# Bilinear feature interaction on eight cores: all transposes of x first, one step buffer filled by two engines, and a TensorE loop over the steps of a chunk

## The chip, the cores and the metric

The kernel runs on all 8 cores of one Trainium2 chip. A core has TensorE (PE, matrix products), VectorE (DVE), ScalarE (ACT), GpSimd (POOL) and SyncE (SP), each with an instruction queue of its own; they meet through semaphores, and 16 DMA engines move data between HBM and the core's memory. The time is device microseconds of the slowest core, and a kernel's time is the median over its runs. A profiled execution has a span, from the first to the last instruction of its slowest core, and a time of its own, which is a little longer.

## What is computed

```python
NUM_FIELDS, EMBED_DIM = 32, 64                      # x: (2048, 32, 64), W: (496, 64, 64), float32
i_idx, j_idx = jnp.triu_indices(NUM_FIELDS, k=1)    # 496 pairs of fields, i < j
v_i, v_j = x[:, i_idx, :], x[:, j_idx, :]
y = jnp.einsum('bpd,pde->bpe', v_i, W) * v_j        # (2048, 496, 64)
```

Each pair of fields has its own 64 x 64 matrix. The first field of the pair goes through it, and the result is multiplied by the second field element by element.

## The kernel before

**Split.** A core takes 512 of the 2048 rows and 32 of the 64 output columns of every pair. Its rows are four tiles of 128 (`TILES`), its 32 fields are grouped in eight chunks (`CHUNKS`) of four: the two fields 2c, 2c+1 with many pairs and two from the other end with few. A chunk has 62 pairs, so 1984 output columns, whichever it is. A step is one chunk for one tile; there are 32 steps (`STEPS`), chunk by chunk, four tiles in each. A step writes 128 x 1984 numbers to one of the `stage` buffers and stores them with one DMA.

**TensorE.** A product needs the field transposed (64 embedding entries on the partitions, 128 rows as columns). `turn(p)` does this for two steps: it waits for x (first chunk only) and for a free bank, transposes four windows of two fields each (line 187) into one of two PSUM banks `turn_bank`, and ScalarE copies the bank to one of five buffers `xT` (line 169). `products(s, k)` does one of three units of a step. Each unit has up to two matrix products (line 203), one for each half of the 128 partitions (`half`), which hold different fields and run side by side in the two row halves of the array. Units 0 and 1 are the two parts of the fields with many pairs, unit 2 the fields with few. A unit writes to one of three `slot` buffers of two PSUM banks, in rotation, after the unit three places earlier is done on VectorE (`unit_done`, line 197). In the profile each product shows as two weight loads (PEld) and two MATMUL records. TensorE's stream is written out in full; the turn for the next two steps stands after unit 0 of an even step (line 219).

**VectorE** multiplies each unit from PSUM by the second fields in `x_sb` and writes to `stage`. Where both halves have as many pairs (one unit of each step), one op over both does it (line 243); otherwise one op for each half (line 252). It waits for both halves first (line 235), and for the store that used the stage buffer 16 steps earlier (line 230).

**ScalarE** does only the 16 copies of line 169, **GpSimd** only the identity matrix for the transposes.

**SyncE** issues all DMAs in this order: w of chunk 0, x of tile 0, w of chunk 1, x of tiles 1 to 3, w of chunks 2 to 7 in one (lines 125 to 135), then 32 stores (line 145). Ahead of store s it waits until store s - 2 has landed (`IN_FLIGHT`, line 143) and VectorE is through with step s (line 144).

Of the kernel before, what the change touches and what calls it, by code (L numbers as in the profile page):

```python
# [10 lines left out]
def bilinear_interaction_kernel(  # L11
# [27 lines left out]
    BANK = 512  # L39
    SLOTS = 3  # L40
    TURN_BANKS = 2
    XT_PAIRS = 5
    STAGES = 16
    IN_FLIGHT = 2
    FIRST_WS = 2
    W_COLS, CHUNK_COLS = w.shape[2], out.shape[2]
# [32 lines left out]

    UNITS = 3  # L80

    def halves_through(half, s, k):

        return sum(half == h for b in range(s + 1) for j in range(UNITS if b < s else k + 1)
                   for h, _, _, _ in unit_of(b // TILES, j))
# [8 lines left out]
    with ExitStack() as ctx:  # L94
# [3 lines left out]
        def sem(name):  # L98
# [1 line left out]

        x_sb = sb("x_sb", [ROWS, TILES, F, D])

        xT = [sb(f"xT{r}", [2 * D, 2, 2, ROWS]) for r in range(XT_PAIRS)]
        w_raw = sb("w_raw", [2 * D, CHUNKS, W_COLS])
        stage = sb("stage", [ROWS, STAGES, CHUNK_COLS])
        ident = sb("ident", [ROWS, ROWS])

        slot = [ctx.enter_context(nc.psum_tensor(f"slot{s}", [ROWS, 2 * BANK], fp32)) for s in range(SLOTS)]
        turn_bank = [ctx.enter_context(nc.psum_tensor(f"turn_bank{r}", [2 * D, 2, 2, ROWS], fp32))
                     for r in range(TURN_BANKS)]  # L110

        ident_zero = sem("ident_zero")
# [3 lines left out]
        rest_loaded = sem("rest_loaded")  # L116
        turned = sem("turned")
        xT_ready = sem("xT_ready")
        products_ready = [sem(f"products_ready{half}") for half in range(2)]
        unit_done = sem("unit_done")  # L120
        stored = [sem(f"stored{r}") for r in range(STAGES)]

        def sync_program(sp):
            def load_x(t):
                sp.dma_start(x_sb[:, t].rearrange("b f d -> b (f d)")[:, 0:X_COLS],  # L125
                             x_v[t, :, 0:X_COLS]).then_inc(x_loaded[t], 16)

            def load_w(c):
                sp.dma_start(w_raw[:, c, :], w[c, :, :]).then_inc(w_loaded[c], 16)  # L129

            for n in range(TILES):
                if n < FIRST_WS:
                    load_w(n)
                load_x(n)
            sp.dma_start(w_raw[:, FIRST_WS:CHUNKS, :],
                         w[FIRST_WS:CHUNKS, :, :].rearrange("c p n -> p c n")).then_inc(rest_loaded, 16)

            for s in range(STEPS):
                c, t = divmod(s, TILES)
                if s >= IN_FLIGHT:  # L140

                    f = s - IN_FLIGHT
                    sp.wait_ge(stored[f % STAGES], 16 * (f // STAGES + 1))
                sp.wait_ge(unit_done, UNITS * (s + 1))
                sp.dma_start(out_v[c, t, :, :], stage[:, s % STAGES, :]).then_inc(stored[s % STAGES], 16)


            for s in range(STEPS - IN_FLIGHT, STEPS):
                sp.wait_ge(stored[s % STAGES], 16 * (s // STAGES + 1))

        def gpsimd_program(pool):
# [3 lines left out]
            nc.gpsimd.affine_select(out=ident[:, :], in_=ident[:, :], compare_op=ALU.not_equal, fill=1.0,  # L155
                                    base=0, pattern=[[-1, ROWS]], channel_multiplier=1).then_inc(ident_ready, 1)

        def scalar_program(act):

            for p in range(STEPS // 2):  # L160
                act.wait_ge(turned, p + 1)
                if p >= XT_PAIRS:

                    for half in range(2):
                        last = 2 * (p - XT_PAIRS + (1 - half) * TILES // 2) + 1
                        act.wait_ge(products_ready[half], halves_through(half, last, UNITS - 1))
                turn, stacked = turn_bank[p % TURN_BANKS], xT[p % XT_PAIRS]

                nc.scalar.copy(stacked[:, :, :, :], turn[:, :, :, :]).then_inc(xT_ready, 1)  # L169

        def tensor_program(pe):

            pe.wait_ge(ident_ready, 1)

            def turn(p):

                c = 2 * p // TILES
                if p >= TURN_BANKS:

                    pe.wait_ge(xT_ready, p - TURN_BANKS + 1)  # L180
                firsts = [2 * c, 2 * (DUOS - 1 - c) - 1]
                for i in range(2):
                    t = (2 * p + i) % TILES
                    if c == 0:
                        pe.wait_ge(x_loaded[t], 16)
                    for g, first in enumerate(firsts):
                        done = nc.tensor.transpose(turn_bank[p % TURN_BANKS][:, g, i, :],  # L187
                                                   x_sb[:, t, first:first + 2].rearrange("b m d -> b (m d)"),
                                                   ident[:, :])
                done.then_inc(turned, 1)  # L190

            def products(s, k):

                c, number = s // TILES, UNITS * s + k
                if number >= SLOTS:

                    pe.wait_ge(unit_done, number - SLOTS + 1)
                g = 1 if k == 2 else 0
                for half, field, p, q in unit_of(c, k):

                    stacked = xT[(s - TILES if g and half == 0 else s) // 2 % XT_PAIRS]
                    start = pairs_of(2 * c + half) if g else 0
                    nc.tensor.matmul(slot[number % SLOTS][:, half * BANK:half * BANK + (q - p) * E],  # L203
                                     stacked[half * D:(half + 1) * D, g, s % 2, :],
                                     w_raw[half * D:(half + 1) * D, c, (start + p) * E:(start + q) * E],
                                     start=True, stop=True,
                                     tile_position=(half * D, 0)).then_inc(products_ready[half], 1)

            turn(0)
            for s in range(STEPS):  # L210
                c, t = divmod(s, TILES)

                pe.wait_ge(xT_ready, s // 2 + 1)
                if t == 0 and c <= FIRST_WS:
                    pe.wait_ge(w_loaded[c] if c < FIRST_WS else rest_loaded, 16)
                for k in range(UNITS):
                    products(s, k)

                    if s < STEPS - 2 and ((s, k) == (1, UNITS - 1) if s < 2 else s % 2 == 0 and k == 0):
                        turn(s // 2 + 1)  # L220

        def vector_program(dve):
            for s in range(STEPS):
                c, t = divmod(s, TILES)
                if c == 0:

                    dve.wait_ge(x_loaded[t], 16)
                if s >= STAGES:

                    dve.wait_ge(stored[s % STAGES], 16 * (s // STAGES))  # L230
                for k in range(UNITS):
                    number = UNITS * s + k
                    pieces = unit_of(c, k)
                    for half, field, p, q in pieces:
                        dve.wait_ge(products_ready[half], halves_through(half, s, k))  # L235
                    if k < 2 and len({q - p for _, _, p, q in pieces}) == 1 and len(pieces) == 2:

                        _, field, p, q = pieces[0]
                        a, b = (place_of(c, f) + u for _, f, u, _ in pieces)
                        n = q - p  # L240
                        window = x_sb[:, t, field + 1 + p:field + 1 + q, 0:E]
                        out_a = stage[:, s % STAGES, a * E:(a + n) * E].rearrange("b (p e) -> b p e", e=E)
                        done = nc.vector.tensor_tensor(  # L243
                            bass.AP(out_a.tensor, out_a.offset, [out_a.ap[0], ((b - a) * E, 2), (E, n), (1, E)]),
                            slot[number % SLOTS][:, :].rearrange("b (m p e) -> b m p e", m=2, e=E)[:, :, 0:n, :],
                            bass.AP(window.tensor, window.offset,
                                    [window.ap[0], ((pieces[1][1] + pieces[1][2] - field - p) * D, 2), (D, n), (1, E)]),
                            ALU.mult)
                    else:
                        for half, field, p, q in pieces:  # L250
                            a = place_of(c, field) + p
                            done = nc.vector.tensor_tensor(  # L252
                                stage[:, s % STAGES, a * E:(a + q - p) * E].rearrange("b (p e) -> b p e", e=E),
                                slot[number % SLOTS][:, half * BANK:half * BANK + (q - p) * E]
                                .rearrange("b (p e) -> b p e", e=E),
                                x_sb[:, t, field + 1 + p:field + 1 + q, 0:E], ALU.mult)
                    done.then_inc(unit_done, 1)

        sync_program(nc.sync)
        gpsimd_program(nc.gpsimd)  # L260
# [54 lines left out]
```

## Time and profile before

| | us |
|---|---|
| Median of 3 runs | 124.2 (123.87 to 124.47) |
| The profiled execution, time | 124.36 |
| The profiled execution, span of its slowest core | 122.7 |
| Spans of the eight cores | 120.6 to 122.7 |
| Busy in the span: PE, DVE, ACT, POOL | 79.4, 78.3, 10.6, 0.7 |
| Moved by DMA | 40.77 MB, 332 GB/s over the span |

Busy time is what an engine spent on its instructions; waiting does not count. An engine can be busy for long without setting the end of the program, so the waits of the queue that ends it, and the busy shares of single stretches, are read beside it.

### The profile page before, as it was taken

What the parts mean: (1) busy time and instruction counts of PE and PEld (TensorE: products, weight loads), DVE (VectorE), ACT (ScalarE), POOL (GpSimd) and SP (SyncE); (2) the same over time, 40 slices, a digit from 0 to 9 for tenths busy, and PEclk for the clock granted to TensorE, in tenths of its full rate; (3) what the DMA queues carried; (4) which work ended last, traced back from release to release, by engine and by line L of the source; (5) the groups of instructions that cost most, each with busy time, mean ns of one, the idle gap of its engine ahead of it and who ended that gap; (6) DMA issues with size and microseconds to landing.
All of it is one profiled execution on the core that took longest, in us unless ns stands there. A gap on an engine that the chain in (4) does not pass through costs nothing.

```text
span 122.7 us, 1280 instructions; the slowest of 8 cores (120.6 to 122.7 us)
## 1 busy us (share of the span) xinstructions
PE 79.4 (65%) x440; PEld 40.7 (33%) x440; DVE 78.3 (64%) x156; ACT 10.6 (9%) x17; POOL 0.7 (1%) x6
## 2 busy tenths in 40 slices
PE   0001289799998989889899999999998840000000
PEld 0000045344444535445354464554554400000000
DVE  0000016779899898989999999999999990000000
ACT  4000100110110101101011010110110000000000
POOL 2000000000000000000000000000000000000000
PEclk9999999999999999999999999999999998555555
DMA  2989999999999969998899999996969999999995
GB/s 34 311 270 308 342 331 321 338 322 438 383 347 352 318 238 380 398 347 323 334 349 352 362 380 365 347 349 225 401 243 414 370 360 349 349 354 352 344 360 228
DMA packets 6261, 40.77 MB, mean 332 GB/s; under 512 B 624, under 2 KB 624, under 8 KB 6256
## 3 DMA queue, kind: packets, MB, share of 16 engines
q1 hardware_dynamic: 6256, 40.70, 92.2%
q8 instruction: 3, 0.05, 0.2%
q14 instruction: 2, 0.02, 0.1%
HBM read 8.19 MB, written 32.51 MB: 332 GB/s over the span
## 4 chain that ended last, share of the span: by engine, by line
DVE 31%; PE 30%; DMA 10%; issue 9%; SPq 1%; ACT 1%; DVEq 0%
PE slot L203 24%; DVE stage L252 24%; DMA x_sb<-x 10%; DVE stage L243 7%; PE turn_bank L187 5%; ACT xT L169 1%; SPq L129 1%; SPq L125 0%; DVEq L235 0%
## 5 line engine op out<-in xcount | busy, mean ns | idle before, releaser
L203 PE MATMUL slot<-w_raw,xT 64*128 64x448 f32 (+12 forms) x376 | 70.2, 491 | 7.1 <-DVE stage L252 4.0
L252 DVE TENSOR_TENSOR stage<-slot,x_sb 128x448 f32<-128x448 f32 (+12 forms) x124 | 52.9, 484 | 20.2 <-PE slot L203 19.7
L203 PEld LDWEIGHTS slot<-w_raw,xT 64*128 64x128 f32 x376 | 33.9, 191 | 37.0 <-issue 15.3
L243 DVE TENSOR_TENSOR stage<-slot,x_sb 128x960 f32<-128x960 f32 (+7 forms) x32 | 29.4, 919 | 2.8 <-PE slot L203 2.6
L187 PE MATMUL turn_bank<-ident,x_sb 128*128 128x128 f32 x64 | 11.2, 296 | 13.6 <-DMA x_sb<-x 13.6
L169 ACT COPY xT<-turn_bank 128x512 f32<-128x512 f32 x16 | 9.4, 585 | 80.6 <-PE turn_bank L187 80.6
L187 PEld LDWEIGHTS turn_bank<-ident,x_sb 128*128 128x128 f32 x64 | 6.9, 145 | 21.6 <-issue 16.5
L169 ACT ACT_TABLE_LOAD x1 | 1.3, 1283 | 0.7 <-PEq L300 0.7
L155 POOL TENSOR_SCALAR_AFFINE_SELECT ident<-ident 128x128 f32<-128x128 f32 x1 | 0.3, 292 | 0.2 <-POOL ident L153 0.2
L153 POOL MEMSET ident<- 128x128 f32 x1 | 0.2, 204 | 0.3 <-POOLq L300 0.3
L300 POOL MEMSET const-bfloat16-1.0<- 128x1 bf16 x1 | 0.1, 101 | 0.0
L300 POOL MEMSET const-uint8-127<- 128x1 uint8 x1 | 0.1, 101 | 0.0
L300 POOL MEMSET const-float32-0.0<- 128x1 f32 x1 | 0.1, 98 | 0.2 <-issue 0.2
L300 POOL MEMSET const-float32-1.0<- 128x1 f32 x1 | 0.1, 98 | 0.0
## 6 DMA issues: line engine op xcount, KB each, us to landing
out<-stage SPq DMA_DIRECT2D x32, 992.0 KB, 5.8
x_sb<-x SPq DMA_DIRECT2D x4, 1008.0 KB, 13.2
w_raw<-w SPq DMA_DIRECT2D x1, 2976.0 KB, 24.7
w_raw<-w SPq DMA_DIRECT2D x2, 496.0 KB, 7.0
```

Of the source, the lines that this page charges most:

```text
L129: sp.dma_start(w_raw[:, c, :], w[c, :, :]).then_inc(w_loaded[c], 16)
L153: nc.gpsimd.memset(ident[:, :], 0.0).then_inc(ident_zero, 1)
L155: nc.gpsimd.affine_select(out=ident[:, :], in_=ident[:, :], compare_op=ALU.not_equal, fill=1.0, base=0, pattern=[[-1, ROWS]], channel_mult ...
L169: nc.scalar.copy(stacked[:, :, :, :], turn[:, :, :, :]).then_inc(xT_ready, 1)
L187: done = nc.tensor.transpose(turn_bank[p % TURN_BANKS][:, g, i, :], x_sb[:, t, first:first + 2].rearrange("b m d -> b (m d)"), ident[:, :])
L203: nc.tensor.matmul(slot[number % SLOTS][:, half * BANK:half * BANK + (q - p) * E], stacked[half * D:(half + 1) * D, g, s % 2, :], w_raw[ha ...
L243: done = nc.vector.tensor_tensor(bass.AP(out_a.tensor, out_a.offset, [out_a.ap[0], ((b - a) * E, 2), (E, n), (1, E)]), slot[number % SLOTS ...
L252: done = nc.vector.tensor_tensor(stage[:, s % STAGES, a * E:(a + q - p) * E].rearrange("b (p e) -> b p e", e=E), slot[number % SLOTS][:, h ...
L300: nc = _bacc.Bacc("TRN2", target_bir_lowering=False, num_devices=1)
```

## The change

- The loads: x of all four tiles goes first, then w of chunks 0 and 1, then the rest.
- All 64 transposes stand at the head of TensorE's stream, 16 for each tile, in 16 banks of four (two PSUM banks in turn). ScalarE copies each bank to one large `xT`, which holds all fields of all tiles.
- For each step two engines copy its four fields from `xT` to the one buffer `xT_step`: ScalarE the lower 64 partitions (half 0), GpSimd the upper 64 (half 1). Each waits until TensorE has done all products of the step before on its half (`products_ready`), and reports on its `step_xT_ready`.
- TensorE's products read only `xT_step`, so the four steps of a chunk are the same instructions: a loop (`Fori`) of four passes for each of the eight chunks. Its semaphores are counted down by what it waits for: both halves of `step_xT_ready` at the start of a pass, and one `slot_free` ahead of each unit. Unit k always writes to `slot[k]`.
- VectorE does one op for each half in all units and waits for that half alone. It frees slots 0 and 1 when their unit is done, and slot 2 when it has done half 0 of the next step's unit 0.
- `stage` has 13 buffers in place of 16, and a store waits for `step_done`.

The diff, without the functions that it replaces (they are printed above):

```diff
-    XT_PAIRS = 5
-    STAGES = 16
+    STAGES = 13
...
+    TURNS = 4
+    def windows(q):
+        return [2 * j if j < CHUNKS else 2 * (DUOS - 1 - (j - CHUNKS)) - 1 for j in range(TURNS * q, TURNS * (q + 1))]
+    BANKS_A_TILE = 2 * CHUNKS // TURNS
...
-        xT = [sb(f"xT{r}", [2 * D, 2, 2, ROWS]) for r in range(XT_PAIRS)]
+        xT = sb("xT", [2 * D, TILES, 2 * CHUNKS, ROWS])
+        xT_step = sb("xT_step", [2 * D, 2, ROWS])
...
-        turn_bank = [ctx.enter_context(nc.psum_tensor(f"turn_bank{r}", [2 * D, 2, 2, ROWS], fp32))
+        turn_bank = [ctx.enter_context(nc.psum_tensor(f"turn_bank{r}", [2 * D, TURNS, ROWS], fp32))
                      for r in range(TURN_BANKS)]
...
+        step_xT_ready = [sem(f"step_xT_ready{half}") for half in range(2)]
         products_ready = [sem(f"products_ready{half}") for half in range(2)]
-        unit_done = sem("unit_done")
+        slot_free = [sem(f"slot_free{k}") for k in range(UNITS)]
+        step_done = sem("step_done")
...
-            for n in range(TILES):
-                if n < FIRST_WS:
-                    load_w(n)
-                load_x(n)
+            for t in range(TILES):
+                load_x(t)
+            for c in range(FIRST_WS):
+                load_w(c)
...
-                sp.wait_ge(unit_done, UNITS * (s + 1))
+                sp.wait_ge(step_done, s + 1)
                 sp.dma_start(out_v[c, t, :, :], stage[:, s % STAGES, :]).then_inc(stored[s % STAGES], 16)
...
             for s in range(STEPS):
                 c, t = divmod(s, TILES)
+                pool.wait_ge(xT_ready, BANKS_A_TILE * (t + 1) if c == 0 else BANKS_A_TILE * TILES)
+                if s:
+                    pool.wait_ge(products_ready[1], halves_through(1, s - 1, UNITS - 1))
+                nc.gpsimd.tensor_copy(xT_step[D:2 * D, :, :],
+                                      xT[D:2 * D, t, c:c + CHUNKS + 1:CHUNKS, :]).then_inc(step_xT_ready[1], 1)
+        def scalar_program(act):
+            for b in range(BANKS_A_TILE * TILES):
+                t, q = divmod(b, BANKS_A_TILE)
+                act.wait_ge(turned, b + 1)
+                nc.scalar.copy(xT[:, t, TURNS * q:TURNS * (q + 1), :],
+                               turn_bank[b % TURN_BANKS][:, :, :]).then_inc(xT_ready, 1)
             for s in range(STEPS):
                 c, t = divmod(s, TILES)
                 if c == 0:
+                    act.wait_ge(xT_ready, BANKS_A_TILE * (t + 1))
+                if s:
+                    act.wait_ge(products_ready[0], halves_through(0, s - 1, UNITS - 1))
+                if c == 0:
+                    nc.scalar.copy(xT_step[0:D, 0, :], xT[0:D, t, 0, :]).then_inc(step_xT_ready[0], 1)
+                else:
+                    nc.scalar.copy(xT_step[0:D, :, :],
+                                   xT[0:D, t, c:c + CHUNKS:CHUNKS - 1, :]).then_inc(step_xT_ready[0], 1)
+        def tensor_program(pe):
+            pe.wait_ge(ident_ready, 1)
+            for b in range(BANKS_A_TILE * TILES):
+                t, q = divmod(b, BANKS_A_TILE)
+                if q == 0:
+                    pe.wait_ge(x_loaded[t], 16)
+                if b >= TURN_BANKS:
+                    pe.wait_ge(xT_ready, b - TURN_BANKS + 1)
+                for i, first in enumerate(windows(q)):
+                    done = nc.tensor.transpose(turn_bank[b % TURN_BANKS][:, i, :],
+                                               x_sb[:, t, first:first + 2].rearrange("b m d -> b (m d)"),
+                                               ident[:, :])
+                done.then_inc(turned, 1)
+            for c in range(CHUNKS):
+                if c <= FIRST_WS:
+                    pe.wait_ge(w_loaded[c] if c < FIRST_WS else rest_loaded, 16)
+                with pe.Fori(0, TILES):
+                    for half in range(2):
+                        pe.wait_ge(step_xT_ready[half], 1).then_inc(step_xT_ready[half], -1)
+                    for k in range(UNITS):
+                        pe.wait_ge(slot_free[k], 1).then_inc(slot_free[k], -1)
+                        g = 1 if k == 2 else 0
+                        for half, field, p, q in unit_of(c, k):
+                            start = pairs_of(2 * c + half) if g else 0
+                            nc.tensor.matmul(slot[k][:, half * BANK:half * BANK + (q - p) * E],
+                                             xT_step[half * D:(half + 1) * D, g, :],
+                                             w_raw[half * D:(half + 1) * D, c, (start + p) * E:(start + q) * E],
+                                             start=True, stop=True,
+                                             tile_position=(half * D, 0)).then_inc(products_ready[half], 1)
+        def vector_program(dve):
+            for k in range(UNITS - 1):
+                dve.sem_inc(slot_free[k], 1)
+            for s in range(STEPS):
+                c, t = divmod(s, TILES)
+                if c == 0:
                     dve.wait_ge(x_loaded[t], 16)
                 if s >= STAGES:
                     dve.wait_ge(stored[s % STAGES], 16 * (s // STAGES))
                 for k in range(UNITS):
...
+                    for half, field, p, q in unit_of(c, k):
                         dve.wait_ge(products_ready[half], halves_through(half, s, k))
...
+                        a = place_of(c, field) + p
                         done = nc.vector.tensor_tensor(
...
-                    done.then_inc(unit_done, 1)
+                            stage[:, s % STAGES, a * E:(a + q - p) * E].rearrange("b (p e) -> b p e", e=E),
+                            slot[k][:, half * BANK:half * BANK + (q - p) * E].rearrange("b (p e) -> b p e", e=E),
+                            x_sb[:, t, field + 1 + p:field + 1 + q, 0:E], ALU.mult)
+                        if half == 0 and k == 0:
+                            done.then_inc(slot_free[UNITS - 1], 1)
+                    done.then_inc(slot_free[k] if k < UNITS - 1 else step_done, 1)
```

On PE, at the head of the stream before: rows with the waits that stand ahead of them. `turn_bank` are transposes, `slot` are products.

```order
L187 MATMUL turn_bank<-ident,x_sb 128x128 [waits barrier_Pool_Activation_PE_DVE_SP_release,x_loaded0,ident_ready]
L187 MATMUL turn_bank<-ident,x_sb 128x128
L187 MATMUL turn_bank<-ident,x_sb 128x128 [waits x_loaded1]
L187 MATMUL turn_bank<-ident,x_sb 128x128
L203 MATMUL slot<-w_raw,xT 128x512 [waits w_loaded0,xT_ready]
L203 MATMUL slot<-w_raw,xT 128x480 x3
L203 MATMUL slot<-w_raw,xT 128x32
L203 MATMUL slot<-w_raw,xT 128x512 [waits unit_done,xT_ready]
L203 MATMUL slot<-w_raw,xT 128x480
L203 MATMUL slot<-w_raw,xT 128x480 [waits unit_done]
L203 MATMUL slot<-w_raw,xT 128x480
L203 MATMUL slot<-w_raw,xT 128x32 [waits unit_done]
```

The same engine after, from the last of the transposes through the loop of chunk 0 to the head of chunk 1's.

```order
L209 MATMUL turn_bank<-ident,x_sb 128x128 [waits xT_ready]
L209 MATMUL turn_bank<-ident,x_sb 128x128 x3
L217 UNCONDITIONAL_BRANCH [waits w_loaded0]
L227 MATMUL slot<-w_raw,xT_step 128x512 [waits step_xT_ready0,step_xT_ready1,slot_free0]
L227 MATMUL slot<-w_raw,xT_step 128x480
L227 MATMUL slot<-w_raw,xT_step 128x480 [waits slot_free1]
L227 MATMUL slot<-w_raw,xT_step 128x480
L227 MATMUL slot<-w_raw,xT_step 128x32 [waits slot_free2]
L217 REGISTER_ALU
L217 COMPARE_AND_BRANCH
L217 UNCONDITIONAL_BRANCH [waits w_loaded1]
```

The transposes of tiles 2 and 3 and of the other chunks have moved from between the products to ahead of the first; a pass of the loop has its own waits for both step copies.

On DVE, the first two steps before:

```order
L252 TENSOR_TENSOR stage<-slot,x_sb 128x512 [waits barrier_Pool_Activation_PE_DVE_SP_release,products_ready1,products_ready0,x_loaded0]
L252 TENSOR_TENSOR stage<-slot,x_sb 128x480
L243 TENSOR_TENSOR stage<-slot,x_sb 128x2x480 [waits products_ready1,products_ready0]
L252 TENSOR_TENSOR stage<-slot,x_sb 128x32 [waits products_ready1]
L252 TENSOR_TENSOR stage<-slot,x_sb 128x512 [waits products_ready1,products_ready0,x_loaded1]
L252 TENSOR_TENSOR stage<-slot,x_sb 128x480
L243 TENSOR_TENSOR stage<-slot,x_sb 128x2x480 [waits products_ready1,products_ready0]
L252 TENSOR_TENSOR stage<-slot,x_sb 128x32 [waits products_ready1]
```

and the first two steps after:

```order
L249 TENSOR_TENSOR stage<-slot,x_sb 128x512 [waits barrier_Pool_Activation_PE_DVE_SP_release,products_ready0,x_loaded0]
L249 TENSOR_TENSOR stage<-slot,x_sb 128x480 [waits products_ready1]
L249 TENSOR_TENSOR stage<-slot,x_sb 128x480 [waits products_ready0]
L249 TENSOR_TENSOR stage<-slot,x_sb 128x480 [waits products_ready1]
L249 TENSOR_TENSOR stage<-slot,x_sb 128x32 [waits products_ready1]
L249 TENSOR_TENSOR stage<-slot,x_sb 128x512 [waits products_ready0,x_loaded1]
L249 TENSOR_TENSOR stage<-slot,x_sb 128x480 [waits products_ready1]
L249 TENSOR_TENSOR stage<-slot,x_sb 128x480 [waits products_ready0]
L249 TENSOR_TENSOR stage<-slot,x_sb 128x480 [waits products_ready1]
L249 TENSOR_TENSOR stage<-slot,x_sb 128x32 [waits products_ready1]
```

The joined op over both halves has become two ops, and each op waits for its own half.

## Rows read from the trace of the kernel before

**Rows 1.** Waits of the store queue; columns: us in all, times, longest us

```profile
SPq L145 <- DMA out<-stage: 78.1, 30, 4.3
```

**Rows 2.** Stretches: length; busy of PE, PEld, DVE, ACT, POOL; PEclk, DMA share, GB/s

```profile
29.20:60.00 30.80, 28.22 (x168) 14.35 (x167) 28.66 (x59) 3.51 (x6) 0.00 (x0) 1.00 0.95 349
60.00:100.00 40.00, 37.27 (x222) 19.37 (x220) 39.35 (x82) 4.10 (x7) 0.00 (x0) 1.00 0.90 345
```

**Rows 3.** Timeline, 0 to 32 us: start us, us, engine, line, operation [idle before]

```profile
1.17 0.29 POOL L155 TENSOR_SCALAR_AFFINE_SELECT ident<-ident 128x128 f32<-128x128 f32 x1 [0.23 <-POOL ident L153]
...
4.42 0.68 SPq L135 DMA_DIRECT2D w_raw<-w  x1
...
15.66 6.67 PE L203 MATMUL slot<-w_raw,xT 64*128 64x512 f32 x20 [0.67 <-ACT xT L169]
...
17.92 1.26 DVE L252 TENSOR_TENSOR stage<-slot,x_sb 128x512 f32<-128x512 f32 x2 [17.92 <-PE slot L203]
18.23 0.33 PEld L203 LDWEIGHTS slot<-w_raw,xT 64*128 64x128 f32 x1 [0.37 <-issue]
...
21.63 0.19 PEld L203 LDWEIGHTS slot<-w_raw,xT 64*128 64x128 f32 x1 [0.18 <-issue]
...
22.27 0.66 PE L187 MATMUL turn_bank<-ident,x_sb 128*128 128x128 f32 x4
...
22.96 0.58 ACT L169 COPY xT<-turn_bank 128x512 f32<-128x512 f32 x1 [7.35 <-PE turn_bank L187]
...
23.60 1.12 PE L203 MATMUL slot<-w_raw,xT 64*128 64x512 f32 x4 [0.67 <-ACT xT L169]
...
24.90 1.26 DVE L252 TENSOR_TENSOR stage<-slot,x_sb 128x512 f32<-128x512 f32 x2 [0.94 <-PE slot L203]
```

**Rows 4.** Timeline, 98 to 102 us

```profile
98.99 1.08 PE L203 MATMUL slot<-w_raw,xT 64*128 64x448 f32 x4 [0.43 <-DVE stage L252]
...
100.18 1.19 DVE L252 TENSOR_TENSOR stage<-slot,x_sb 128x448 f32<-128x448 f32 x2
```

**Rows 5.** Page, DMA issues: count, KB each, median us from issue to landing

```profile
w_raw<-w SPq DMA_DIRECT2D x1, 2976.0 KB, 24.7
w_raw<-w SPq DMA_DIRECT2D x2, 496.0 KB, 7.0
```

**Rows 6.** Page, its head

```profile
span 122.7 us, 1280 instructions; the slowest of 8 cores (120.6 to 122.7 us)
```

**Rows 7.** Line 145, the stores

```profile
DMA to landing us min/median/max: 4.6/5.8/11.3
```

**Rows 8.** Line 125, the loads of x

```profile
L125 SPq DMA_DIRECT2D x_sb<-x x4: 417/648/892, 1.2 to 3.8; - x4
...
DMA to landing us min/median/max: 7.7/13.2/16.5
```

**Rows 9.** Timeline, 50 to 58 us

```profile
50.18 0.33 PEld L203 LDWEIGHTS slot<-w_raw,xT 64*128 64x128 f32 x4 [0.52 <-issue]
50.21 0.93 PE L203 MATMUL slot<-w_raw,xT 64*128 64x416 f32 x4 [0.31 <-DVE stage L252]
```

**Rows 10.** Groups by shape: count, then busy us, mean ns, idle before

```profile
L252 DVE TENSOR_TENSOR stage<-slot,x_sb 128x480 f32<-128x480 f32 x12 | 7.8, 650 | 0.1
...
L252 DVE TENSOR_TENSOR stage<-slot,x_sb 128x288 f32<-128x288 f32 x12 | 5.4, 448 | 0.0
L243 DVE TENSOR_TENSOR stage<-slot,x_sb 128x960 f32<-128x960 f32 x4 | 4.6, 1156 | 0.6 <-PE slot L203 0.6
...
L252 DVE TENSOR_TENSOR stage<-slot,x_sb 128x512 f32<-128x512 f32 x4 | 2.8, 689 | 19.7 <-PE slot L203 19.7
...
L203 PE MATMUL slot<-w_raw,xT 64*128 64x32 f32 x8 | 1.4, 255 | 0.0
```

**Rows 11.** Waits of the engines: us in all, times, longest us

```profile
PEld slot L203 <- issue: 15.3, 50, 0.7
```

More of the change, by code:

```diff
@@ L156, in gpsimd_program @@
                                     base=0, pattern=[[-1, ROWS]], channel_multiplier=1).then_inc(ident_ready, 1)
-        def scalar_program(act):
[L160 to L169, printed above, removed]
+            for s in range(STEPS):
[5 more added lines that the diff above has]
+                                      xT[D:2 * D, t, c:c + CHUNKS + 1:CHUNKS, :]).then_inc(step_xT_ready[1], 1)
@@ new lines, in scalar_program @@
+        def scalar_program(act):
+            for b in range(BANKS_A_TILE * TILES):
[3 more added lines that the diff above has]
+                               turn_bank[b % TURN_BANKS][:, :, :]).then_inc(xT_ready, 1)
+            for s in range(STEPS):
+                c, t = divmod(s, TILES)
+                if c == 0:
[7 more added lines that the diff above has]
+                                   xT[0:D, t, c:c + CHUNKS:CHUNKS - 1, :]).then_inc(step_xT_ready[0], 1)
@@ L171, in tensor_program @@
         def tensor_program(pe):
             pe.wait_ge(ident_ready, 1)
[L175 to L189, printed above, removed]
-                done.then_inc(turned, 1)
@@ L192, in products @@
[L192 to L214, printed above, removed]
-                    pe.wait_ge(w_loaded[c] if c < FIRST_WS else rest_loaded, 16)
[L216 to L220, printed above, removed]
+            for b in range(BANKS_A_TILE * TILES):
[8 more added lines that the diff above has]
+                                               ident[:, :])
+                done.then_inc(turned, 1)
@@ L231, in vector_program @@
                 for k in range(UNITS):
-                    number = UNITS * s + k
-                    pieces = unit_of(c, k)
-                    for half, field, p, q in pieces:
+                    for half, field, p, q in unit_of(c, k):
                         dve.wait_ge(products_ready[half], halves_through(half, s, k))
[L236 to L242, printed above, removed]
-                        done = nc.vector.tensor_tensor(
[L244 to L256, printed above, removed]
```

## The prediction

> **What bounds the kernel now.** I read the waits of the store queue first, because SP ends the program: it waited 78.1 us in all for earlier stores to land, before 30 of its 32 stores [rows 1]. Then the stretches of the span: from 29.2 to 100 us the DMA engines are 0.90 to 0.95 busy at 345 to 349 GB/s, and in the last 40 us of it VectorE is busy for 39.35 [rows 2]. VectorE therefore sets the pace of the compute, but not the end: its first product op starts at 17.92 [rows 3] and its last ends at 100.18 + 1.19 = 101.4 [rows 4], so a step of compute takes (101.4 - 17.9) / 32 = 2.61 us. The stores take longer. All loads are in at 4.4 + 24.7 = 29.1 (issue [rows 3], landing [rows 5]), the span ends at 122.7 [rows 6], and (122.7 - 29.1) / 32 = 2.92 us a store. So **the bound is the DMA**, and the compute ends 21.3 us ahead of it. A store needs at least 4.6 us from issue to landing [rows 7], so the last VectorE op could end at 122.7 - 4.6 - 0.1 = 118.0 without moving the end: **16.6 us of slack** is what the change may use up. It can hardly win: bytes, queue and the two stores in flight stay the same.
>
> **The change, part by part.** It turns a pipeline that runs ahead of itself into a hand-off per step, so I count the start, the length of a step, and the end.
>
> *The start.* Before, two tiles of x and the first w stood ahead of the first product. Now PE does 64 transposes in 16 banks first, so the last tile of x must land. It landed at 3.8 + 16.5 = 20.3 [rows 8] with four x and two w in front. The two w, 496 KB each [rows 5], now stand behind it; at 345 GB/s [rows 2] this brings x forward by 2.9 us, to 17.4. The first w lands 1.5 us after that, the second another 1.5, the rest at about 29 for the third chunk: all earlier than they are used, so nothing for them; if the first w were later than 22.4, each us of that would be one. The last tile's four banks follow. Four transposes took 0.66 at 22.27, a copy 0.58 [rows 3]. The start is at TensorE's lower level: the clock row of the profile reads full throughout, but a weight load took 0.33 at 18.23 and 0.19 at 21.63 [rows 3], so 1.2 GHz at first, 2.4 GHz by 21.6. With two banks in turn I take 4 x 1.0 + 0.6 = 4.6 us (at the full level 3.2: 0.66 and four copies of 0.64 with their hand-over), so 22.0. ScalarE's step copy stands in its queue behind all 16 bank copies, which costs 0.3, and 0.1 to PE. **First product at 22.4**, against 15.66; bounds 20.9 and 22.8.
>
> *A step.* All four fields of a step lie in the one xT_step. Its copies wait for the last products of the step before; PE waits for both copies. Within the step PE's third unit waits until VectorE has done the first half of unit 0 (slot_free2). That is a closed chain, which the kernel before does not have:
> - unit 0 on PE. In chunk 0 (512 and 480 columns) 1.12, from 23.60 to 24.72 [rows 3]. For 416 and 384 columns it is 50.18 to 51.14, 0.96 [rows 9]; the line through both gives 0.75 for chunk 7 (288 columns).
> - to VectorE: 0.18 there (24.72 to 24.90) with two waits, 0.03 from the transposes to ScalarE (22.93 to 22.96) [rows 3]; I take 0.10.
> - VectorE on half 0 of unit 0: 0.69 for 512, 0.45 for 288 [rows 10].
> - back to PE: 0.06 is the nearest row (ScalarE's end at 23.54, PE at 23.60 [rows 3]); the wait now also counts down and is an instruction of its own, so 0.10.
> - unit 2: in chunk 0 one product of 32 columns, two records of 0.26 [rows 10] that partly overlap, 0.33; in chunk 7 448 and 480 columns, 98.99 to 100.07, 1.08 [rows 4].
> - to the copying engine 0.05, by the same two rows.
> - the copy, which no row shows. ScalarE took 0.58 for 512 elements [rows 3], so 256 cost between half and all of it, 0.29 to 0.58. GpSimd took 0.29 for a select over 128 [rows 3], so 256 cost between that and twice it, 0.29 to 0.58. Both run at once and the later one counts, so I take 0.45, a little above the middle.
> - back to PE: 0.06 for one wait, as above, but three counting waits now stand ahead of the weight load, so 0.20; ends 0.06 and 0.35.
>
> Chunk 0: 1.12 + 0.10 + 0.69 + 0.10 + 0.33 + 0.05 + 0.45 + 0.20 = 3.04. Chunk 7: 0.75 + 0.10 + 0.45 + 0.10 + 1.08 + 0.05 + 0.45 + 0.20 = 3.18. **Mean 3.11 us a step**, over both VectorE's own pace and the stores' 2.92. Beside the chain, at no cost, lie unit 1 on PE, the rest of VectorE's step, and the loop's add and branches (under the copy; without that cover, up to what PE's weight loads wait for "issue" now, 15.3 us in 50 times, 0.31 each [rows 11]). VectorE's joined op is split: 1156 against 2 x 650 ns [rows 10], 0.14 a step, so its own pace is 2.75, still below 3.11; without that cover the split costs 4.6 us in all. The transposes that leave the steps, and the three stage buffers that go, change nothing while the compute is slower than the stores; when it is not, 13 buffers still hold the seven steps by which it was ahead at its end (21.3 / 2.92).
>
> The Trainium skill, GPSIMD Engine Reference, section 3.1, gives 769 ns for a loop over 512 elements; half of it, an estimate, is 0.385, and no run here shows it. By that the step would be 0.065 shorter and the sum 2 us lower; I stay with the rows.
>
> *Slow first steps.* At the lower level unit 0 and its way to VectorE took 15.66 to 17.92, against 23.60 to 24.90 [rows 3]: 0.96 more. Unit 1 then comes onto the path too; about 1.45 a step. It lasted 6.0 us from the first product (15.66 to 21.63 [rows 3]), so two steps: **+2.9**; ends 0 (TensorE is at 2.4 GHz when the loop starts) and 4.4.
>
> *The end.* The last step from PE's start to VectorE's end: 0.75 + 0.10 + 0.45 + 0.10 + 1.08 + 0.10 + 0.6 + 0.65 = 3.8. Then 0.1 to SP and 4.6 for the store [rows 7], with no older store to wait for.
>
> *Sum.* 22.4 + 31 x 3.11 (96.4) + 2.9 + 3.8 + 0.1 + 4.6 = 130.2 us of span. The profiled execution took 124.36 with a span of 122.7 [rows 6], so 1.66 around it; it lies 0.16 over the median of 124.2. That gives **131.8 us**.
>
> **The rivals.**
> 1. *Not slower: the hand-off fits under the stores.* Its place is the copy and the waits between two steps. If the chain takes 2.87 us a step or less (0.24 less than I count), the last store is issued by 118.1 and the DMA sets the end as now: stores from 29.1 on at 2.92 each, 122.7 of span, **124.4 us**. For it: copies at 0.29 and the waits at their low ends give about 2.8, and the margin is thin. Against: several terms must lie at their low ends together. 0.13, of that 0.05 for slightly faster and 0.08 for within 0.5% (about what a measurement of this kernel can tell from no change).
> 2. *The GpSimd copy is held up by VectorE.* If it ran only when VectorE is through with its step, the chain would go through that whole step: 1.2 to VectorE's start, 2.6 on it, 0.7 for copy and waits, 4.5 a step; if half of the steps met it, 3.8 and **153 us**. For or against it no row speaks, as GpSimd does nothing beside VectorE here. 0.07. By the Trainium skill, GPSIMD Engine Reference, section 1, the two share an SBUF interface and collide when VectorE has two SBUF inputs; here one is in PSUM, so by that page it would not happen.
> 3. *TensorE stays at 1.2 GHz*, as PE now pauses for about 0.7 us in each step. Steps of 4.5 us throughout give 22.4 + 31 x 4.5 + 9 + 1.7, **173 us**. Against: with a pause of 0.43 [rows 4] it ran at 2.4 GHz. 0.05.
> 4. *Each pass of the loop stalls PE's fetch* beyond the copy that covers it. At the longest "issue" wait of 0.7 [rows 11], 32 times: +22, **154 us**. The body is some 30 instructions, so 0.04. The Trainium skill, Runtime: NRT & Kernel Launch, section "Instruction fetch mechanics", says that a taken branch breaks the sequential fetch if its target is not at hand; no run here shows one.
>
> **How the numbers follow.** The forecast has 0.71, rival 1 0.13, the others 0.16. The predicted time is the forecast's, 131.8. Its range: the copy's -0.16 to +0.13 and the waits' -0.10 to +0.13 a step make -8 to +8 us if all go together, the start and the clock -4.4 to +1.9. Downward the DMA's floor stops it near 124; upward I take 141. From 124.0 to 141.0 the range holds the forecast and most of rival 1, and leaves out the other rivals and the faster tail, some 2 in 10. Faster by over 0.5%: 0.05. Within 0.5%: 0.08. Slower by over 0.5%: the rest, 0.87.
>
> **What would show it right or wrong.** First product near 22.4; PE's weight loads at a step's start released by the GpSimd or ScalarE copy, about 0.7 us after the last product; steps of 3.0 to 3.2 us; VectorE idle some 0.4 us a step; SP waiting for VectorE and no longer for its stores; the last store landing about 4.6 after the last product op. It is wrong if SP still waits for stores at the end (rival 1), if the GpSimd copy takes well over 0.58 (2), if the products in the middle last twice as long (3), or if PE's loads wait for "issue" with both copies done (4).

## The result, and the profile after

The changed kernel takes **132.85 us** (132.69 to 133.04, 6 runs) where the kernel before takes 124.43 on the same chip; the ratio is 1.068, with a 95% interval of 1.065 to 1.071. Forecast were 131.8 us, 124 to 141, and slower. Where single runs of a kernel fell into the chip's slower state, its time in this document is the median of its other runs.

The page of the profile after: its head, the engines' busy time, the DMA queue, and two rows of its costliest groups (after the bar: busy us, mean ns; then idle before it and what ended it).

```profile
span 131.2 us, 1535 instructions; the slowest of 8 cores (129.5 to 131.2 us)
...
PE 82.8 (63%) x440; PEld 42.5 (32%) x440; DVE 81.9 (62%) x188; ACT 22.7 (17%) x49; POOL 13.5 (10%) x38
...
q1 hardware_dynamic: 6256, 40.70, 81.6%
...
L227 PE MATMUL slot<-w_raw,xT_step 64*128 64x448 f32 (+12 forms) x376 | 72.2, 475 | 33.2 <-PEq L223 31.7
...
L174 POOL COPY xT_step<-xT 64x256 f32<-64x256 f32 x32 | 12.8, 401 | 108.9 <-PE slot L227 98.6
```

The waits of the store queue, which answer to [rows 1]:

```profile
SPq L155 <- DVE stage L249: 86.0, 30, 3.1
...
SPq L156 <- DMA out<-stage: 0.5, 1, 0.5
```

The sides have changed: 78.1 us of waiting for stores have become 0.5, and SP now waits 86.0 us for VectorE. The stretches tell the same (columns as in [rows 2]):

```profile
60.00:100.00 40.00, 26.77 (x145) 12.73 (x144) 31.51 (x76) 5.25 (x13) 5.21 (x13) 1.00 0.77 315
```

VectorE is busy for 31.51 of 40 us, where it was 39.35, and the DMA engines are 0.77 busy, where they were 0.90. Neither an engine nor the DMA is full: the time lies in a chain of hand-offs. One turn of it in chunk 0 can be read from the timeline of the start (columns as in [rows 3]):

```profile
9.30 1.56 PEld L209 LDWEIGHTS turn_bank<-ident,x_sb 128*128 128x128 f32 x8 [0.22 <-ACT xT L182]
...
11.15 0.42 PEld L209 LDWEIGHTS turn_bank<-ident,x_sb 128*128 128x128 f32 x4 [0.29 <-DMA x_sb<-x]
...
18.10 1.09 PE L209 MATMUL turn_bank<-ident,x_sb 128*128 128x128 f32 x8 [0.48 <-DMA x_sb<-x]
...
21.10 0.30 ACT L192 COPY xT_step<-xT 64x128 f32<-64x128 f32 x1
...
21.84 2.42 PE L227 MATMUL slot<-w_raw,xT_step 64*128 64x512 f32 x10 [1.26 <-PEq L223]
22.34 0.20 PEld L227 LDWEIGHTS slot<-w_raw,xT_step 64*128 64x128 f32 x2 [0.21 <-issue]
...
25.06 0.33 PEld L227 LDWEIGHTS slot<-w_raw,xT_step 64*128 64x128 f32 x4 [0.92 <-issue]
...
26.29 2.48 DVE L249 TENSOR_TENSOR stage<-slot,x_sb 128x512 f32<-128x512 f32 x5 [0.77 <-PE slot L227]
...
27.10 0.29 PEld L227 LDWEIGHTS slot<-w_raw,xT_step 64*128 64x128 f32 x2 [0.89 <-issue]
27.64 0.40 POOL L174 COPY xT_step<-xT 64x256 f32<-64x256 f32 x1 [2.85 <-PE slot L227]
28.35 0.33 PEld L227 LDWEIGHTS slot<-w_raw,xT_step 64*128 64x128 f32 x4 [0.96 <-issue]
```

The turn runs from TensorE's weight load at 25.06 to the next step's at 28.35: unit 0 reaches VectorE at 26.29, its first op (0.69) lets unit 2 load at 27.10, unit 2's end starts GpSimd's copy at 27.64, and 0.31 after that copy's end TensorE loads again. Two steps of chunk 7 and the end, from the timeline of 119 to 131.2 us:

```profile
120.12 0.78 PEld L227 LDWEIGHTS slot<-w_raw,xT_step 64*128 64x128 f32 x8 [1.58 <-issue]
...
120.98 1.45 DVE L249 TENSOR_TENSOR stage<-slot,x_sb 128x288 f32<-128x288 f32 x4 [0.52 <-PE slot L227]
121.55 0.33 PEld L227 LDWEIGHTS slot<-w_raw,xT_step 64*128 64x128 f32 x4 [0.65 <-issue]
121.58 1.08 PE L227 MATMUL slot<-w_raw,xT_step 64*128 64x448 f32 x4 [0.28 <-PEq L223]
...
122.79 0.40 POOL L174 COPY xT_step<-xT 64x256 f32<-64x256 f32 x1 [2.94 <-PE slot L227]
123.46 0.78 PEld L227 LDWEIGHTS slot<-w_raw,xT_step 64*128 64x128 f32 x8 [1.58 <-issue]
...
125.94 1.19 DVE L249 TENSOR_TENSOR stage<-slot,x_sb 128x448 f32<-128x448 f32 x2 [0.17 <-PE slot L227]
```

The first product is at 21.84 and the last step starts at 123.46, with 31 steps between the loads at 21.81 and 123.46: 3.28 us each. VectorE ends at 127.13, its last store lands 4.07 us later, at 131.2.

### The profile page after: what moved, and what is told of

Same layout as the page of the kernel before. It is cut to its first block and busy times, and to the rows that moved or that the text cites. A ratio compares the mean times of both kernels' runs of the same rounds, so it can differ in the third digit from the quotient of the medians.

```text
span 131.2 us, 1535 instructions; the slowest of 8 cores (129.5 to 131.2 us)
## 1 busy us (share of the span) xinstructions
PE 82.8 (63%) x440; PEld 42.5 (32%) x440; DVE 81.9 (62%) x188; ACT 22.7 (17%) x49; POOL 13.5 (10%) x38
## 5 line engine op out<-in xcount | busy, mean ns | idle before, releaser
L249 DVE TENSOR_TENSOR stage<-slot,x_sb 128x448 f32<-128x448 f32 (+12 forms) x188 | 81.9, 502 | 45.2 <-PE slot L227 45.2
L227 PE MATMUL slot<-w_raw,xT_step 64*128 64x448 f32 (+12 forms) x376 | 72.2, 475 | 33.2 <-PEq L223 31.7
L227 PEld LDWEIGHTS slot<-w_raw,xT_step 64*128 64x128 f32 x376 | 34.4, 185 | 70.5 <-issue 67.4
L194 ACT COPY xT_step<-xT 64x256 f32<-64x256 f32 x28 | 11.3, 405 | 81.0 <-PE slot L227 81.0
L174 POOL COPY xT_step<-xT 64x256 f32<-64x256 f32 x32 | 12.8, 401 | 108.9 <-PE slot L227 98.6
L209 PE MATMUL turn_bank<-ident,x_sb 128*128 128x128 f32 x64 | 10.6, 316 | 10.0 <-DMA x_sb<-x 9.4
L209 PEld LDWEIGHTS turn_bank<-ident,x_sb 128*128 128x128 f32 x64 | 8.1, 160 | 12.3 <-issue 7.5
L192 ACT COPY xT_step<-xT 64x128 f32<-64x128 f32 x4 | 1.2, 297 | 8.4 <-PE slot L227 8.4
```

The lines of the kernel that those rows point to most:

```text
L174: nc.gpsimd.tensor_copy(xT_step[D:2 * D, :, :], xT[D:2 * D, t, c:c + CHUNKS + 1:CHUNKS, :]).then_inc(step_xT_ready[1], 1)
L192: nc.scalar.copy(xT_step[0:D, 0, :], xT[0:D, t, 0, :]).then_inc(step_xT_ready[0], 1)
L194: nc.scalar.copy(xT_step[0:D, :, :], xT[0:D, t, c:c + CHUNKS:CHUNKS - 1, :]).then_inc(step_xT_ready[0], 1)
L209: done = nc.tensor.transpose(turn_bank[b % TURN_BANKS][:, i, :], x_sb[:, t, first:first + 2].rearrange("b m d -> b (m d)"), ident[:, :])
L227: nc.tensor.matmul(slot[k][:, half * BANK:half * BANK + (q - p) * E], xT_step[half * D:(half + 1) * D, g, :], w_raw[half * D:(half + 1) * ...
L249: done = nc.vector.tensor_tensor(stage[:, s % STAGES, a * E:(a + q - p) * E].rearrange("b (p e) -> b p e", e=E), slot[k][:, half * BANK:ha ...
```

## The experiments

Each was timed against the kernel before on the same chip; the ratio is to that, with its 95% interval. The theory: a closed chain per step sets the time, because there is one step buffer; the later start is hidden wherever the chain is open. The rivals: the start itself is the loss (A), the loop's branches (B), the copies alone (C).

**Two step buffers.** One part undone: the copies may run one step ahead. GpSimd's edit is shown, ScalarE's is alike; a pass of the loop does two steps.

```diff
-                with pe.Fori(0, TILES):
+                with pe.Fori(0, TILES // 2):
+                  for r in range(2):
...
-                if s:
-                    pool.wait_ge(products_ready[1], halves_through(1, s - 1, UNITS - 1))
-                nc.gpsimd.tensor_copy(xT_step[D:2 * D, :, :],
+                if s >= 2:
+                    pool.wait_ge(products_ready[1], halves_through(1, s - 2, UNITS - 1))
+                nc.gpsimd.tensor_copy(xT_step[s % 2][D:2 * D, :, :],
```

> The changed kernel with two step buffers in place of one, so that the copies of a step wait for the products of the step before the last; a pass of the loop does two steps. Theory (one buffer closes a chain through unit 0, VectorE, unit 2 and the copies, 3.27 us a step in its trace; the later start is hidden under the stores): the copies leave the path, a step falls to VectorE's own 2.6 us, the stores set the end again, 124 to 125 us. Rival A (what was lost is the start, 21.8 us against 15.7): still 130 or more. Rival B (the loop's branches stall TensorE): still about 132.9, or 130 with half the passes.

124.81 us, ratio 1.003 (1.001 to 1.006). VectorE's last op ends at 104.3, and SP waits for its stores again:

```profile
SPq L156 <- DMA out<-stage: 75.8, 30, 4.4
```

With all else of the change in place, loop, late start and split ops, one more buffer gives back all but 0.3% of the time. Rivals A and B fall.

**The loop written out.**

```diff
-                with pe.Fori(0, TILES):
+                for t in range(TILES):
```

> The changed kernel with TensorE's loop written out, the waits as they are. Theory (the branch runs while unit 2's products do): no change, 132.4 to 133.4 us. Rival B (the loop's branches stall TensorE): over 3 us faster, 130 or less.

132.88 us, ratio 1.068 (1.065 to 1.072): no change. In the profile after, the 32 branches took 0.08 to 0.34 us each of TensorE's queue, under unit 2 and the copies. Rival B falls by itself, too.

**Slot 2 freed at the end of its own step.** The copies stay as they are.

```diff
-            for k in range(UNITS - 1):
+            for k in range(UNITS):
                 dve.sem_inc(slot_free[k], 1)
...
-                        if half == 0 and k == 0:
-                            done.then_inc(slot_free[UNITS - 1], 1)
                     done.then_inc(slot_free[k] if k < UNITS - 1 else step_done, 1)
+                dve.wait_ge(step_done, s + 1)
+                dve.sem_inc(slot_free[UNITS - 1], 1)
```

> The changed kernel with slot 2 freed when VectorE is through with the step that used it, not after half 0 of the next step's unit 0; VectorE waits for its own last op and then counts slot_free2 up. The copies stay. Theory (unit 2's wait for VectorE is a leg of the chain): unit 2 follows unit 1 at once, a step is 2.05 on TensorE and 0.81 for the copies, 2.86 us, just under the stores' 2.92, so 124.4 to 127 us. Rival C (the copies alone make the chain, TensorE would not have been sooner): 132.9 us.

124.59 us, ratio 1.002 (0.999 to 1.005). Its timeline around 70 us:

```profile
69.94 1.53 PEld L227 LDWEIGHTS slot<-w_raw,xT_step 64*128 64x128 f32 x12 [1.26 <-issue]
...
72.05 0.40 POOL L174 COPY xT_step<-xT 64x256 f32<-64x256 f32 x1 [2.39 <-PE slot L227]
72.73 1.24 PEld L227 LDWEIGHTS slot<-w_raw,xT_step 64*128 64x128 f32 x10 [1.26 <-issue]
```

All 12 weight loads of a step follow each other within 1.53 us, the step is 72.73 - 69.94 = 2.79 us, and the copies still stand between two steps. So unit 2's wait for VectorE is a leg of the chain, 0.49 us of it, and rival C falls.

**No step copy.** The products read the large `xT`, both engines' step copies are gone, and the loop is written out; all transposes still come first. The line of the products is shown.

```diff
...
-                                             xT_step[half * D:(half + 1) * D, g, :],
+                                             xT[half * D:(half + 1) * D, t, c + g * (CHUNKS - 1 + half), :],
...
```

> The changed kernel without the step copies: products read the large xT, TensorE's loop is written out. The late start, the 64 transposes at the head, the slots and VectorE's ops stay. Theory: 124 to 125 us, with the first product still near 21.8, since the start is hidden under the stores once no chain follows it. Rival A (what was lost is the start): 130 or more.

124.61 us, ratio 1.002 (0.999 to 1.006). Its first products and first VectorE op:

```profile
19.23 2.45 PE L208 MATMUL slot<-w_raw,xT 64*128 64x512 f32 x10
...
20.47 3.86 DVE L230 TENSOR_TENSOR stage<-slot,x_sb 128x512 f32<-128x512 f32 x7 [20.47 <-PE slot L208]
```

The first product is at 19.23, not near 21.8 as I wrote: x landed 1.3 us sooner in this execution, and no step copy stands ahead. It is still 3.6 us later than in the kernel before, and that costs nothing. Rival A falls by itself, too.

**Plain waits.** The loop is written out, and TensorE waits for growing counts, without counting down.

```diff
-                with pe.Fori(0, TILES):
+                for t in range(TILES):
...
-                        pe.wait_ge(step_xT_ready[half], 1).then_inc(step_xT_ready[half], -1)
+                        pe.wait_ge(step_xT_ready[half], c * TILES + t + 1)
...
-                        pe.wait_ge(slot_free[k], 1).then_inc(slot_free[k], -1)
+                        pe.wait_ge(slot_free[k], c * TILES + t + 1)
```

> The changed kernel with TensorE's loop written out and its waits as plain waits for a growing count, which do not count down. Theory (from the end of the GpSimd copy to TensorE's weight load it takes 0.28 us, where one plain wait took 0.06): a step is 0.10 to 0.20 us shorter, 127 to 130 us. Rival (the 0.28 is the way of the semaphore, not the counting): 132.9 us.

124.11 us, ratio 0.998 (0.995 to 1.001): the whole loss is gone, more than the theory expected (127 to 130 us) and against the rival. Its timeline around 70 us:

```profile
70.82 0.40 POOL L174 COPY xT_step<-xT 64x256 f32<-64x256 f32 x1 [2.59 <-PE slot L227]
71.29 0.94 PEld L227 LDWEIGHTS slot<-w_raw,xT_step 64*128 64x128 f32 x8 [1.06 <-ACT xT_step L194]
...
73.81 0.40 POOL L174 COPY xT_step<-xT 64x256 f32<-64x256 f32 x1 [2.59 <-PE slot L227]
```

From the copy's end to the weight load it is now 71.29 - 71.22 = 0.07 us, where it was 0.27 (123.19 to 123.46 in the rows above). The step is 73.81 - 70.82 = 2.99 us, 0.29 shorter: 0.20 here and some 0.06 at unit 2's wait. VectorE ends at 117.2, just before the 118.0 from which the stores set the end, and SP waits for its stores again:

```profile
114.43 2.75 DVE L249 TENSOR_TENSOR stage<-slot,x_sb 128x288 f32<-128x288 f32 x6 [0.29 <-PE slot L227]
...
SPq L156 <- DMA out<-stage: 67.5, 30, 4.3
```

Since the loop alone costs nothing, what costs here are the waits that count down, which the loop brings with it. In the changed kernel each of the 160 is an instruction of its own on TensorE's queue; here 35 such instructions are left (columns: count, min/median/max ns, first and last start in us; first two rows of the changed kernel, then two of this run):

```profile
L220 PEldq EVENT_SEMAPHORE  x64: 51/51/51, 21.4 to 123.2; - x64
L223 PEldq EVENT_SEMAPHORE  x96: 51/51/51, 21.7 to 124.8; - x96
...
L220 PEldq EVENT_SEMAPHORE  x3: 51/51/51, 19.5 to 44.7; - x3
L223 PEldq EVENT_SEMAPHORE  x32: 51/848/1399, 19.6 to 112.2; - x32
```

So the edit takes away the counting and most of the separate instructions at once, and no run tells which of the two costs.

**The joined op of VectorE put back.** (The code of line 243 of the kernel before, on unit 1.)

```diff
-                    for half, field, p, q in unit_of(c, k):
+                    pieces = unit_of(c, k)
+                    if k == 1:
...
+                            slot[k][:, :].rearrange("b (m p e) -> b m p e", m=2, e=E)[:, :, 0:n, :],
...
+                        done.then_inc(slot_free[k], 1)
+                        continue
+                    for half, field, p, q in pieces:
```

> The changed kernel with VectorE's op on unit 1 joined over both halves again. Theory (VectorE is idle in each step, and half 0 of unit 0, which is on the chain, stays as it is): no change, 132.4 to 133.4 us. Rival (VectorE's own pace counts): 0.14 us a step, 4.5 us faster, 128.4 us.

132.81 us, ratio 1.068 (1.062 to 1.074): no change. The split is free, as VectorE idles in each step.

**Copies of twice the length.** Each window is written twice (a step of zero in the source), and the second copy of it is not used.

```diff
-                nc.gpsimd.tensor_copy(xT_step[D:2 * D, :, :],
-                                      xT[D:2 * D, t, c:c + CHUNKS + 1:CHUNKS, :])
+                nc.gpsimd.tensor_copy(xT_step[D:2 * D, :, :].rearrange("p (a g) r -> p a g r", a=2),
+                                      twice(xT[D:2 * D, t, c:c + CHUNKS + 1:CHUNKS, :]))
```

> The changed kernel with step copies of twice the length: each window is written twice, 512 elements for 256, and the second copy of it is not used. Theory (the copies are on the chain, one to one): a GpSimd copy of 0.6 to 0.8 us for 0.40, 0.2 to 0.4 more a step, 139 to 145 us. Rival (the copies are hidden behind the wait for slot 2): 132.9 us.

139.77 us, ratio 1.126 (1.119 to 1.133). Its copies by group:

```profile
L177 POOL COPY xT_step<-xT 64x512 f32<-64x512 f32 x32 | 19.6, 614 | 108.6 <-PE slot L230 98.2 <-ACT xT L185 10.3
L197 ACT COPY xT_step<-xT 64x512 f32<-64x512 f32 x28 | 17.3, 618 | 81.0 <-PE slot L230 81.0
```

GpSimd's copy is 0.213 us longer (614 against 401 ns); 31 of them are 6.6 us, and the time rose by 6.9. A step of chunk 7 went from 3.34 to 3.55 us (weight loads at 122.84 and 126.39). The copies are on the chain, one to one.

**The old order of loads.**

```diff
             for t in range(TILES):
+                if t < FIRST_WS:
+                    load_w(t)
                 load_x(t)
-            for c in range(FIRST_WS):
-                load_w(c)
```

> The changed kernel with the loads in the order of the kernel before (w, x, w, x, x, x, rest). The last tile of x then lands at about 20.3 us in place of 18.1. Theory (nothing hides the start while the chain sets the end): 2.3 us slower, 135.1 us. Rival (the start is hidden under the stores in this kernel too): 132.9 us.

136.23 us, ratio 1.098 (1.090 to 1.106). Its first products:

```profile
25.36 2.42 PE L227 MATMUL slot<-w_raw,xT_step 64*128 64x512 f32 x10 [1.29 <-PEq L223]
```

They start 3.52 us later than at 21.84, and the time rose by 3.4. The start goes into the end one to one while the chain binds, and for nothing where it does not (no step copy, above). The size was missed (2.3 us expected): x landed 2.2 us later, but TensorE was still at the lower level until about 20.2 us (four weight loads took 0.56 us at 19.90 and 0.42 at 20.75), so most of its transposes ran slowly, and those of the last tile began at 21.43 although its x had landed at 20.3.

**Three stores in flight**, first in the kernel before, then in the one with plain waits, to see whether a version beats both.

```diff
-    IN_FLIGHT = 2
+    IN_FLIGHT = 3
```

> The kernel before with three stores in flight in place of two. Theory (the stores are bound by what the DMA engines move, 345 GB/s in the middle, and not by the wait for a store to land): no change, 123.8 to 124.9 us. Rival (a gap between stores, which a third would fill): 122 us or less.

125.99 us, ratio 1.012 (1.008 to 1.016).

> The changed kernel with TensorE's loop written out, plain waits, and three stores in flight. Theory: as with two, 123.8 to 124.9 us, since the stores' bytes set the end. Rival (VectorE's end at 117 us leaves a reserve that a third store in flight turns into time): 122 us or less.

125.17 us, ratio 1.007 (1.003 to 1.010). Neither is faster; both are a little slower than the kernel before. No version here beats the kernel before by more than its interval.

## Why the prediction was right, and where it was not

**The bound before, and the slack: right.** Four versions with a late start, three of them with the step copies, came out within 0.4% of the kernel before, at 124.1 to 124.8 us, although VectorE's ends lie between 100.9 and 117.2.

**The closed chain: right, shown by its legs.** A second buffer opened it, an earlier slot 2 or plain waits made it short enough, and longer copies went in one to one. Rival 1 was to decide at 0.24 us a step less than I counted. From the measured start and last step the point is (118.0 - 3.7 - 21.8) / 31 = 2.98 us, and plain waits (2.99, from a start some 0.8 us earlier) were just enough.

**The length of a step: right in kind, too short by 0.17.** 3.28 against 3.11, so 31 x 0.17 = 5.3 us. The legs, measured against predicted:

| leg | chunk 0 | chunk 7 |
|---|---|---|
| unit 0 and to VectorE | 1.23, predicted 1.22 | 0.86, predicted 0.85 |
| VectorE's first op | 0.69, 0.69 | 0.45, 0.45 |
| to TensorE | 0.12, 0.10 | 0.12, 0.10 |
| unit 2 and to the copy | 0.54, 0.38 | 1.24, 1.13 |
| GpSimd's copy | 0.40, 0.45 | 0.40, 0.45 |
| back to TensorE | 0.31, 0.20 | 0.27, 0.20 |
| a step | 3.29, 3.04 | 3.34, 3.18 |

Mis-sized were the way to GpSimd (its copy starts 0.13 after unit 2's end, at 122.79 after 121.58 + 1.08; I took 0.05), the three counting waits, and unit 2 of 32 columns. The copy was a little shorter than my value. In chunk 7 the hand-overs came out 0.21 over in all, where my range allowed the waits 0.13.

VectorE was idle 0.77 us in a step of chunk 0 and 0.69 in chunk 7, not 0.4: the step was longer, and its work a step is 81.9 / 32 = 2.56 us, not 2.75, as the 2.61 from which I had that was a pace with waits in it.

The Trainium skill, GPSIMD Engine Reference, section 3.1, by which I had estimated 0.385, comes within 0.02 of the measured 0.401. That is luck: for 512 elements, where the Trainium skill has 769 ns for its loop, the copy here took 614 ns, and half of that is 307.

**The slow first steps: wrong.** The step that failed is "It lasted 6.0 us from the first product, so two steps: +2.9". It was 0, the low end. TensorE's level rose while it did nothing but transposes: eight weight loads took 1.56 us at 9.30, four took 0.42 at 11.15, and two side by side for the first products took 0.20 at 22.34; in the kernel before one took 0.33 as late as 18.23 [rows 3]. The first three steps start at 21.81, 25.06 and 28.35, with no longer one among them. I had carried over that the level rises with the products, from an execution in which only four transposes ran ahead of them. The start gained by it, too: with the last tile of x in at 18.1 the four banks took 3.1 us, not 4.6.

**The start and the end: right within 0.6 us, the start by terms that offset each other.** First product at 21.84 against 22.4: the last x landed at 18.1 and not 17.4, its four banks took 1.5 us less, and from the last bank's copy to the first product it took 0.64 for 0.4. The last step took 3.67 against 3.8, and the last store 4.07 with its issue against 4.7.

The sum: -0.6 for the start, +5.3 for the steps, -2.9 for the slow steps, -0.1 and -0.6 for the end make +1.0, from 130.2 to 131.2 of span. Around the span lay 133.04 - 131.2 = 1.84 us, not 1.66. (My own terms add up to 131.7, not 131.8: 130.2 + 1.66 - 0.16.) That the total was closer than its terms is luck, as two of them missed in opposite ways.

**The rivals.** The GpSimd copy is not held up by VectorE: 0.40 us at 11.79 us, before VectorE's first op, and 401 ns in the mean beside it. The Trainium skill, GPSIMD Engine Reference, section 1, names a collision for VectorE ops with two SBUF inputs; the trace agrees, as these ops have one. TensorE kept 2.4 GHz through pauses of 0.83 us in each step: four weight loads took 0.33 us at 28.35 and at 121.55. The loop did not stall the fetch, though the sign that I had named for it showed: the rows put a step's first load down to "issue", 0.27 us after both copies (123.19 to 123.46). With the loop written out the time is the same, and with plain waits the 0.27 is 0.07, so it was the waits that count down, and not the branches. The Trainium skill, Runtime: NRT & Kernel Launch, "Instruction fetch mechanics", speaks of a branch target that is not at hand, and none of these 32 passes shows such a stall.

## What to carry to other kernels

Before pricing a change to a kernel that stores bind, work out by how much the compute ends ahead of the stores; here 16.6 us of slack swallowed a start later by several us, but not 0.67 us more in each of 32 steps. A single buffer that is refilled between steps closes a loop through every engine that its reader waits for: write that loop down leg by leg, hand-overs among them, because any one leg that is taken out (a second buffer, a slot freed earlier, waits that don't count down) can bring the time back. The same edit then costs one to one or nothing, depending on whether that loop is longer than the step of the stores.

## What I had not expected of the hardware

- A wait that counts its semaphore down is dear on TensorE's queue: 0.27 us from the last release to the weight load with two of them still to pass, 0.07 with plain waits. In all 0.29 us a step, 9 us over the program. Off a closed chain it did not move the end: without step copies 96 such waits stayed, at 124.61 us.
- Transposes alone brought TensorE to 2.4 GHz, at about 11 us, in a stretch in which no product had run. It was about 13 us with two step buffers and 20.2 in the old order of loads, each time ahead of the first product.
- A third store in flight made the kernel before 1.2% slower, with the DMA engines busier (0.99 for 0.90 between 60 and 100 us) at nearly the same GB/s (348 for 345). Why is open; I did not try it further.
- GpSimd's and ScalarE's copies cost nearly the same from SBUF to SBUF: 401 and 405 ns for 256 elements, 614 and 618 for 512. From these I estimate 0.19 us and 0.83 ns an element for both.
